# Sparse attention layer: weight loads, adjacency loads and tile 0's work at other steps

## The diff under test

- SyncE's queue issued Wo, W1, W2 and the two broadcast rows (g2, be2) all in step 1; now Wo goes out in step 1, W1 in step 2, W2 in step 3 and the rows in step 4.
- Job 0 takes its x from the buffer where the first group's x already lies, so its load of 512 KB goes; the buffers for ctxT and xT change places for it.
- Adjacency loads 4 to 9 were issued two a step in steps 1 to 3; now load 4 goes out in the projections, 5 and 6 in step 0, 7 in step 1, 8 in step 2, 9 in step 3.
- Groups 3 and 2 (two aligned slots a tile to gather, where the others have one) move from steps 10 to 13 to steps 6 to 9.
- Tile 0's pieces start two steps later: scores in steps 8 to 14 (6 to 12), softmax in 15 (13) and at a later place in the step, weights in 16 (14 and 15); its sum stays in 17, behind the step's own products.
- GpSimd's last addition of a stored group comes behind the gathers of step 16, and ScalarE takes the edge exponentials earlier in steps 16 to 18.

```diff
@@ -42,7 +42,7 @@
 
 
 
-ORDER = [1, 5, 6, 4, 3, 2, 7, 0]
+ORDER = [1, 5, 3, 2, 6, 4, 7, 0]
 SEQ = [GROUP * g + j for g in ORDER for j in range(GROUP)]
 
 
@@ -112,7 +112,7 @@
 TILE0 = [q for q in BATCHES if q.first][0]
 
 
-GATHER0, SCORE0 = 4, 6
+GATHER0, SCORE0 = 6, 8
 PIECES0 = TILE0.U // 2
 SOFTMAX0 = SCORE0 + PIECES0
 WEIGHTS0 = SOFTMAX0 + 1
@@ -396,6 +396,7 @@
         JOBS.append(job(2, GROUP * ORDER[-1], 0, POST, main))
         JOBS.append(job(2, GROUP * ORDER[-1] + 2, 2, 0, post_signals("e_")))
         LAST = len(JOBS) - 1
+        JOBS[0]["ctxT"], JOBS[0]["xT"] = JOBS[0]["xT"], JOBS[0]["ctxT"]
 
 
         gKT = flat(slots_all[:, 0:KC * N // (2 * D), :]).rearrange("p (k n) -> p k n", k=KC)
@@ -420,7 +421,7 @@
             "s_gprobs s_gpt_ps s_gpt s_gpv s_grl s_gctx s_gctxT_ps s_gctxT").split()]
 
         CONSTS = 21
-        WEIGHT_DMAS = 3
+        ROW_DMAS = 2
         SMALL_DMAS = 3
         PT_TILES = 8
         PT_PARTS = TILES // PT_TILES
@@ -983,8 +984,9 @@
             act.wait_ge(acc_ps, q.b + 1)
             if step_of_job(q)[1] == 0:
                 wait(act, main["attn_ps"], q.group)
+            to = JOBS[0]["ctxT"] if q.group == 0 else ctxT
             for k in range(KC):
-                last = nc.scalar.activation(ctxT[:, k, q.j * P:(q.j + q.T) * P], ps[:, ACC, k * 2 * P:(k * 2 + q.T) * P], ACT.Identity,
+                last = nc.scalar.activation(to[:, k, q.j * P:(q.j + q.T) * P], ps[:, ACC, k * 2 * P:(k * 2 + q.T) * P], ACT.Identity,
                                             bias=bias_v[:, k:k + 1])
             last.then_inc(ctx_ready, 1)
 
@@ -1135,7 +1137,10 @@
                     last.then_inc(q["out_ps"], 1)
 
         def post_act_x(act, q, n):
-            act.wait_ge(q["x_loaded"], (n + 1) * 16)
+            if isinstance(n, int):
+                wait(act, q["x_loaded"], (n if q is not JOBS[LAST] else 1) * 16)
+            else:
+                act.wait_ge(q["x_loaded"], n * 16)
             for k in range(KC):
                 last = nc.scalar.activation(q["xT"][:, k, :], q["xT"][:, k, :], ACT.Identity, bias=bias_o[:, k:k + 1])
             last.then_inc(q["x_biased"], 1)
@@ -1471,20 +1476,20 @@
                 for gap in range(6):
                     for p in q_pairs(i, gap):
                         store_q(p)
-                if i == FIRST_JOB - 1:
+                if i == GATHER0 - 1:
                     load_own(sp, TILE0)
-                if place == 1:
-
-                    if q.group == 0:
-                        sp.wait_ge(s_q_ps, 4)
-                    wait(sp, main["attn_ps"], q.group)
+                if place == 1 and q.group >= 1:
+                    sp.wait_ge(main["attn_ps"], q.group)
                     post_load(sp, JOBS[q.group], q.group, JOBS[q.group]["t"])
                 if i == 1:
                     sp.dma_start(wo[:], woT.rearrange("(k p) n -> p k n", p=P)).then_inc(s_wo, 16)
+                if i == 2:
                     sp.dma_start(w1[:], w1T.rearrange("(k p) n -> p k n", p=P)).then_inc(s_w1, 16)
+                if i == 3:
                     sp.dma_start(w2[:], w2T.rearrange("(k p) n -> p k n", p=P)).then_inc(s_weights, 16)
+                if i == 4:
                     for name, src in (("g2", g2), ("be2", be2)):
-                        sp.dma_start(rows[name][:], src.to_broadcast([P, D])).then_inc(s_weights, 16)
+                        sp.dma_start(rows[name][:], src.to_broadcast([P, D])).then_inc(s_small, 16)
                 if i == S + 1:
                     post_load(sp, JOBS[LAST], 0, JOBS[LAST]["t"])
                 if i == S + 2:
@@ -1559,6 +1564,8 @@
                 pool.dma_start(kv_tiles[:, g * GROUP:(g + 1) * GROUP, :], kv_stage[c % STAGES]).then_inc(s_kv_out[c % STAGES], 16)
                 if c < 2:
                     load_adj(pool, 2 + c)
+                if c == 4:
+                    load_adj(pool, c)
             bias_k(PAIRS - 2)
             bias_k(PAIRS - 1)
             gather_edges(pool, STEPS[0])
@@ -1570,15 +1577,16 @@
                 soon = STEPS[i + 1] if i + 1 < NB else None
                 if soon:
                     gather_aligned(pool, soon)
-                if 0 < i < NB - 3:
+                if i == 0:
+                    load_adj(pool, STEPS[4].h + 1)
+                if i == 3:
+                    load_adj(pool, STEPS[6].h + 1)
+                if 3 < i < NB - 3:
                     load_adj(pool, STEPS[i + 3].h)
 
-                if i >= 1 and apart(STEPS[i - 1]):
-                    pool.wait_ge(own_probs, i + 1)
-                    post_pool_final(pool, JOBS[finished(STEPS[i - 1])], finished(STEPS[i - 1]))
                 if apart(q):
                     pool.wait_ge(own_probs, i + 1)
-                    pool.wait_ge(s_weights, 16 * WEIGHT_DMAS)
+                    pool.wait_ge(s_small, 16 * (SMALL_DMAS + ROW_DMAS))
                     post_pool_gain(pool, JOBS[n - 1], n - 1)
                 if soon:
                     gather_edges(pool, soon)
@@ -1586,8 +1594,14 @@
                     post_pool_rstd(pool, JOBS[n], n, 0)
                 if soon:
                     gather_queries(pool, soon)
-                if 0 < i < NB - 3 and STEPS[i + 3].T > 1:
+                if i < 2:
+                    load_adj(pool, STEPS[5].h + i)
+                if i == 2:
+                    load_adj(pool, STEPS[6].h)
+                if 3 < i < NB - 3 and STEPS[i + 3].T > 1:
                     load_adj(pool, STEPS[i + 3].h + 1)
+                if i >= 1 and apart(STEPS[i - 1]):
+                    post_pool_final(pool, JOBS[finished(STEPS[i - 1])], finished(STEPS[i - 1]))
                 if i == S + 1:
                     post_pool_gain(pool, JOBS[W - 1], W - 1)
                     post_pool_final(pool, JOBS[W - 1], W - 1)
@@ -1693,17 +1707,15 @@
                 rows_act(act, STEPS[i + 1])
                 dense(2)
                 onehot_act(act, STEPS[i + 1])
-                if i == SOFTMAX0:
-                    probs0_act(act)
                 if place == 0 and n >= 0:
                     post_act_norm(act, now, n, 0)
                 edge_exp_act(act, q)
-                if i == WEIGHTS0:
-                    edge_exp0_act(act)
                 if place == 0 and n >= 0:
                     post_act_h1(act, now, n)
                 dense(3)
                 ctx_act(act, q)
+                if i == SOFTMAX0:
+                    probs0_act(act)
                 dense(4)
                 dense(5)
                 if place == 0 and n >= 0:
@@ -1730,6 +1742,9 @@
                 if soon:
                     rows_act(act, soon)
                     onehot_act(act, soon)
+                edge_exp_act(act, q)
+                if i == WEIGHTS0:
+                    edge_exp0_act(act)
                 if i == S:
                     post_act_norm(act, JOBS[W], W, 0)
                 if i == SUM0:
@@ -1737,7 +1752,6 @@
                 relu(2)
                 if i == S + 2:
                     post_act_x(act, JOBS[LAST], 0)
-                edge_exp_act(act, q)
                 if i == S:
                     post_act_h1(act, JOBS[W], W)
                 relu(3)
@@ -1838,7 +1852,7 @@
                 if i == FIRST_JOB:
                     pe.wait_ge(s_q, PAIRS)
                 if i == FIRST_JOB + 1:
-                    pe.wait_ge(s_weights, 16 * WEIGHT_DMAS)
+                    pe.wait_ge(s_weights, 16)
                 if 0 <= i - SCORE0 < PIECES0:
                     queries0_pe(pe, i - SCORE0)
                 dense(0)
@@ -1854,8 +1868,6 @@
                 if 0 <= i - SCORE0 < PIECES0:
                     ell0_pe(pe, i - SCORE0)
                 dense(2)
-                if i == WEIGHTS0:
-                    tr0_pe(pe)
                 tr_pe(pe, q)
                 if place == 0 and n >= 1:
                     dense(3)
@@ -1880,21 +1892,23 @@
                     n, fs = late_ff(i, gap)
                     post_pe_ff(pe, JOBS[n], n, fs)
 
+                dense(0)
+                ell_pe(pe, q)
                 if i == SUM0:
                     sum0_pe(pe, 0)
-                dense(0)
-                ell_pe(pe, q)
                 if i == S + 2:
                     post_pe_attn(pe, JOBS[B1], B1, ctx_ready, S + 1)
                 if i == S:
                     post_pe_attn(pe, JOBS[W], W, ctx_ready, S, (0, 1))
-                if i == SUM0:
-                    sum0_pe(pe, 1)
                 dense(1)
                 if soon:
                     lists_pe(pe, soon)
                 if i == S:
                     post_pe_attn(pe, JOBS[W], W, ctx_ready, S, (2, 3))
+                if i == SUM0:
+                    sum0_pe(pe, 1)
+                if i == WEIGHTS0:
+                    tr0_pe(pe)
                 tr_pe(pe, q)
                 dense(2)
                 if i == S:
@@ -1964,9 +1978,6 @@
                 if soon:
                     cols_dve(dve, soon)
                 norm_probs_dve(dve, q)
-                if i == SOFTMAX0:
```

(10 more changed lines are left out.)

## The computation

```python
mask = adj + eye(4096)
q, k, v = (h @ W.T + b for each)              # 4096 x 256, 8 heads of 32
scores = where(mask == 0, -1e9, q k^T / sqrt(32))
ctx = softmax(scores) @ v
h1 = layer_norm(h + ctx @ Wo.T + bo, ln1)
h2 = layer_norm(h1 + relu(h1 @ W1.T + b1) @ W2.T + b2, ln2)
```

## Where the time went without the edit

| what | before |
| --- | --- |
| median of 3 | 570.89 us |
| profiled execution, its span | 568.33 us, 566.6 us |
| PE busy | 475.1 us (84%) |
| DVE busy | 384.4 us (68%) |
| POOL busy | 271.8 us (48%) |
| ACT busy | 216.1 us (38%) |
| chain that ended last | PE 58%, issue 9%, DVE 9%, POOL 6%, SPq 6%, ACT 6%, DMA 4% |
| W1 load (1024 KB), issue to landing | 31.3 us |
| W2 load (1024 KB), issue to landing | 34.4 us |

### Profiler output for the unedited kernel

The page is one execution under the profiler, slowest core; times in us unless marked ns, Lnnn a source line. Parts: engine busy times, 40 slices in busy tenths (PEclk is TensorE's granted clock), DMA queues, the critical chain, the costliest instruction groups (busy, mean ns, idle before and its releaser), DMA issues.

```text
span 566.6 us, 7367 instructions
## 1 busy us (share of the span) xinstructions
PE 475.1 (84%) x2274; PEld 373.0 (66%) x2274; DVE 384.4 (68%) x1067; ACT 216.1 (38%) x533; POOL 271.8 (48%) x374
## 2 busy tenths in 40 slices
PE   5999969773036899999999999997899859989893
PEld 4888768662024568668758758846784748568682
DVE  0358936776087878979989989999785765353102
ACT  1233324333013633643552472463236424432530
POOL 7544352444034444657668686663325674410502
PEclk9999968997557799999999999999789988899998
DMA  7999365899969798898999999992816443210101
GB/s 179 303 251 320 146 199 175 186 232 207 254 176 189 157 198 178 199 170 201 168 222 215 159 251 199 172 189 63 190 57 135 134 133 106 75 38 2 38 0 40
DMA packets 42843, 92.18 MB, mean 163 GB/s; under 512 B 4904, under 2 KB 20648, under 8 KB 42672
## 3 DMA queue, kind: packets, MB, share of 16 engines
q0 software_dynamic: 16512, 55.60, 51.2%
q1 hardware_dynamic: 24496, 34.22, 17.4%
q10 hardware_dynamic: 1792, 1.85, 1.0%
HBM read 123.61 MB, written 16.80 MB: 248 GB/s over the span
## 4 chain that ended last, share of the span: by engine, by line
PE 58%; issue 9%; DVE 9%; POOL 6%; SPq 6%; ACT 6%; DMA 4%; POOLq 0%; ACTq 0%
PE ps L1119 15%; PE ps L1132 15%; PE ps L1782 10%; SPq L1487 6%; PE ps L1099 4%; POOL slots L1042 2%; PE ps L875 2%; PE ps L1087 2%; ACT xT_all L1166 2%; POOL slots L1032 1%; PE ps L1109 1%; ACT early L1176 1%; PE ps L849 1%; ACT xT_all L1176 1%; PE ps L878 1%
## 5 line engine op out<-in xcount | busy, mean ns | idle before, releaser
L1132 PE MATMUL ps<-w,xT_all 128*128 128x256 f32 x512 | 119.8, 388 | 4.3 <-ACT xT_all L1166 3.9
L1119 PE MATMUL ps<-xT_all,w 128*128 128x512 f32 (+1 forms) x288 | 118.9, 557 | 2.6 <-ACT xT_all L1166 1.8
L1132 PEld LDWEIGHTS ps<-w,xT_all 128*128 128x128 f32 x512 | 96.7, 194 | 18.3 <-ACT xT_all L1166 5.4
L1042 POOL DMA_INDIRECT slots<-kv_table,col_of x54 | 54.3, 1005 | 99.9 <-DVE col_of L619 83.5
L1119 PEld LDWEIGHTS ps<-xT_all,w 128*128 128x128 f32 x288 | 52.5, 192 | 47.9 <-issue 39.8
L1166 ACT ACTIVATE xT_all<-ps,col_table 128x512 f32<-128x512 f32 (+1 forms) x72 | 45.8, 642 | 62.2 <-PE ps L1119 60.2
L1032 POOL DMA_INDIRECT slots<-kv_table,found x48 | 51.0, 1063 | 37.7 <-PE ps L878 16.9
L1782 PE MATMUL ps<-early,xT_all 128*128 128x256 f32 x256 | 60.0, 396 | 5.9 <-DMA early<-in_wqkvT 5.9
L1782 PEld LDWEIGHTS ps<-early,xT_all 128*128 128x128 f32 x256 | 50.4, 199 | 13.7 <-DMA xT_all<-in_xT 4.7
L1050 POOL DMA_INDIRECT work<-q_table,row_of x40 | 42.7, 1069 | 13.5 <-issue 13.5
L530 DVE MAX8 adj_bytes<-adj_bytes 128x8 f32<-128x1024 f32 (+5 forms) x40 | 38.2, 973 | 15.7 <-DMA adj_bytes<-in_adj 15.7
(11 more groups left out here) (178 smaller groups left out, 849.3 us busy)
## 6 DMA issues: line engine op xcount, KB each, us to landing
adj_bytes<-in_adj POOLq DMA_DIRECT2D x31, 512.0 KB
xT_all<-in_xT SPq DMA_DIRECT2D x14, 512.0 KB, 30.1
kv_table<-slots POOLq DMA_DIRECT2D x7, 1024.0 KB, 12.6
slots<-kv_table SPq DMA_DIRECT2D x12, 512.0 KB
out_dram<-early SPq DMA_DIRECT2D x7, 512.0 KB
q_own<-q_table SPq DMA_DIRECT2D x12, 256.0 KB
slots<-in_adj SPq DMA_DIRECT2D x1, 2048.0 KB, 23.9
q_table<-slots SPq DMA_DIRECT2D x8, 256.0 KB, 6.5
```

Source lines behind the costliest of these rows:

```text
L1042: nc.gpsimd.indirect_dma_start(edge_slots(q)[:, u, :], None, kv_dram, bass.IndirectOffsetOnAxis(ap=col_of[q.par][:, u:u + 1], axis=0)).the ...
L1119: last = nc.tensor.matmul(ps[:, q["bank"] + f % 2, 0:q["g"] * P], w1[:, k, f * P:(f + 1) * P], q["h1T"][:, k, :], start=(k == 0), stop=(k ...
L1132: nc.tensor.matmul(to, q["ffT"][:, f, j * P:(j + 1) * P], w2[:, f, :], start=(f == 0), stop=False)
```

## Expected

It took TensorE to set the end from 174 us on, and the feeding loads to bound group 1's steps before. Sum: 16.5 + 2 - 3 + 5 - 1 = 19.5 us, so 551 us, between 543 and 559.

## Measured

Faster: a run takes 3.9% less time than it did.

The changed kernel takes 548.1 us (median of 4, 546.45 to 550.51) against 570.9 us (569.59 to 571.45): the ratio is 0.9607, 95% interval 0.9566 to 0.9649, so 22.8 us less. Its profiled execution took 548.86 us with a span of 547.1 us, 19.5 us less than before's span. The predicted time was 551 us, between 543 and 559.

A forecast was written before the change was run, and what follows sets the result against it.

The forecast's parts named there:

- What set the end: From 174 us on TensorE is busy nearly all the time and sets the end; between 118 and 174 us it is not.
- The queue's wait, put at 16.5 us: Step 3: VectorE's 16.5 us wait for q_own should go nearly whole, with own rows sent ahead of W1 and W2.
- Adjacency and x, put at 2 us: Less x and earlier adjacency relieve the DMA load behind the 9.1 us of waits for gathered queries: 2 us gained.
- 16.5 + 2 - 3: Early terms: q_own wait gone 16.5 us, DMA relief 2 us, own rows of steps 4 and 5 behind weights 3 us back.
- The loss at steps 4 and 5, put at 3 us: W1 and W2, over 31 us each to land, stand ahead of these steps' own rows: 3 us taken back.
- The prediction's way to a slower end: Own rows of steps 4 and 5 each wait 16.5 us behind a weight, giving about 587 us; chance of slower 0.04.
- The later steps, put at 5 us less 1: Moving the softmax and last addition gives back some 5 of 13 us idle; tile 0 costs steps 15 to 17 perhaps 1.
- the step that named tile 0's softmax: Stretch at 376 us: TensorE is idle 5.9 us, where tile 0's softmax sits between VectorE's own work.
- TensorE's 7.4 of 18 us beside a busy GpSimd: Stretch at 449 us: TensorE is idle for 7.4 us, where GpSimd is busy for 12.9 of 18 us.

## Afterwards

### Why the prediction was right, and where its sum was not

**The main cause.** The change takes 22.8 us from 570.9 (ratio 0.9607), and some 14 of them come from the weights, x and adjacency loads ahead of the first dense job. With only these three parts of it the kernel took 555.54 us (ratio 0.9762), the step with the first job began 14.9 us earlier, and the span ended 15.0 us earlier. In the kernel before, VectorE waited 16.5 us for the own rows of step 3, as their load stood in SyncE's queue behind 2.25 MB of weights and two broadcast rows, one of which took 27.05 us to be issued; in the changed kernel that wait is gone. The other 9 us or so come from the later reorderings.

**What set the end.** That TensorE sets the pace once the first job has begun, and that what is won before it reaches the end, held: with the three early parts alone, 14.9 us won at that job's start were 15.0 us at the end.

**The queue's wait, put at 16.5 us.** The size held (14.7 us at step 4), and so did the reason that the queue stood for what was ahead of it and not for the row: with only the broadcast rows moved away, a load of 256 KB took 24.03 us to be issued in the same place, and the kernel took 567.9 us (ratio 0.9989). What was wrong is who brings it. The prediction gave the whole to the spreading of the weights. With this alone the kernel took 565.66 us (ratio 0.9915): step 4 came 11.4 us earlier, but VectorE then waited 11.3 us within it for its own rows, which stood behind W1 and came 25.53 us after their issue.

**Adjacency and x, put at 2 us.** This is the term that was most mis-sized. The changed kernel with the adjacency loads back in steps 1 to 3 took 555.84 us (ratio 0.9767), 7.7 us more by the medians, and at step 6 it was 7.8 us behind. Both together are worth 13.4 us there: with the spread alone step 6 began at 211.1 us, with x left out and the adjacency earlier as well at 197.7. The reason, as the windows show it, is that the DMA engines are full from 104 to 160 us (share 1.00 before, 0.92 after) and half idle ahead of it (0.55 before, 0.75 after, from 60 to 104 us). The prediction took the relief for shorter waits on gathered queries, and these did not shrink (9.1 and 8.9 us). What shrank is the time that own rows lose behind a weight: with the adjacency back they were waited for 13.8 us in step 4 and came 29.41 us after their issue; in the changed kernel nothing waits for them.

Neither does it without the other: the spread alone is told above, and with all weights back in step 1 and the rest kept, the kernel took 558.92 us.

The Trainium skill, "DMA: Bandwidth & Descriptors", under "Issuing engines are not separate DMA queues", says that transfers issued from different engines end up on the same 16 DMA engines and interleave there. The runs agree: adjacency loads on GpSimd's queue made SyncE's queue stand 13.75 us on one load, which took 1.01 us where they were sent earlier.

**Luck in the early sum.** The prediction's early terms, 16.5 + 2 - 3, come to 15.5 us, and the three early parts together measured 15.0. But the spread alone was worth some 5 us and not 13.5, and adjacency and x with it 13.4 us at step 6 and not 2. Two errors of opposite sign and about equal size cancelled.

**The loss at steps 4 and 5, put at 3 us.** In the changed kernel VectorE waits for no own rows there. The loss is real where the adjacency loads are in the way: 11.3 us with the spread alone, 13.8 us with the adjacency back, both in step 4 and behind W1; step 5, behind W2, waited in neither. The prediction's way to a slower end was that both steps wait behind a weight; one of them does, and in these runs only the earlier adjacency closes it.

**The later steps, put at 5 us less 1.** The change is 4.5 us ahead of the kernel with the early parts alone by the spans of one execution each, 7.4 us by the medians, and some 9 by the ratios (0.9762 and 0.9607). So the way was right and the size came out between near and twice the forecast; by the medians the 3.3 us by which the change beat its forecast lie here. But the step that named tile 0's softmax failed: with tile 0's work back in its old steps the kernel took 549.5 us against 548.1. Its move cleared a wait of TensorE of 4.1 us in step 13 and made one of 7.1 us at the start of step 16: with it the kernel was 10.4 us ahead at step 15 and level at step 17. What is left comes with the group order and the order in steps 16 to 18, between two kernels that differ in these alone (555.54 and 549.5 us): from step 16 to step 18 they took 49.9 and 45.0 us. The prediction counted idle time there, TensorE's 7.4 of 18 us beside a busy GpSimd. Of TensorE's wait of 6.1 us on the layer norm's factor, 3.4 us were left with the early parts alone and 2.2 with GpSimd's addition moved as well. The larger part, 3.3 of the 4.9 us, is TensorE's busy time at a higher granted clock: 0.93 for 0.87 in step 16 and 1.00 for 0.93 in step 17. The forecast had no term for the clock. The reorderings were not run one by one, so which of them brings this stays open.

**Not priced.** Bringing the groups with two aligned slots forward costs 2.8 us at step 10, of which 1.6 are back at step 13 (one execution each). It is the largest part of the 4.9 us that the changed kernel gives back between steps 4 and 10.

### What to carry to other kernels

When a queue shows one long issue, look at what is ahead of it and at how full the DMA engines are, not at the transfer that is being issued; moving that one transfer brought nothing here. Look also at the landing: the rows that VectorE waited for had been issued long before, and not the load with the longest issue. Spreading the burst brought some 5 us alone, where the stretch it was spread over had no room, and some 14 with other loads moved out of it or left out. So first move into an idle stretch what can be sent early, on any queue. And a piece of work that is moved off one step's critical place must be looked for in the step to which it goes. Where a stretch gets shorter, compare TensorE's busy time and granted clock before the gain is put down to a wait.

### What the runs showed of the hardware

A DMA instruction's length in the trace can be the backlog of others: the 256 KB of step 3's own rows took 0.33 us to issue in one kernel and 24.03 in another. Loads on one queue (GpSimd's) held up the issue on another (SyncE's): 13.75 us for a load that took 1.01 us where they had gone earlier, at a DMA share of 1.01. And a load that is issued can still be far from landing: own rows behind W1 were waited for until 25.53 and 29.41 us after their issue began; in the kernel before, the own rows of step 3, issued at 151.14 us as the weights ahead of them were landing, were there after 6.38 us.

The Trainium skill, "Perfetto Trace Analysis", under "What 'DMA-bound' means", reads solid DMA slices on an issuing sequencer as descriptor generation and names large descriptors as what matters then. Here the measurement decides otherwise: the same load of 256 KB takes 0.33 or 24.03 us by what is queued ahead of it.

TensorE's granted clock was 0.50 (1.2 GHz) in step 3 both before and after, with the engine busy for under 7 us of the step. After, the low clock covers 18.2 us where it covered 32.1. In step 17, 102 matmul records kept TensorE busy for 22.1 us at a granted clock of 0.93 (early parts alone) and for 20.3 us at 1.00 (all but tile 0's move).
